# Two-layer graph network on one core: earlier store and reload of the degrees, their arithmetic inside the split loop, and selection fields prepared one step ahead

## The edit

The store of the degrees to the scratch moves ahead of the waits and reloads at the end of the first layer; its reload moves from the fourth to the second turn of the loop of x1 loads and transposed count loads. VectorE's copy, reciprocal and scalings of the reloaded degrees, and ScalarE's square root of them, move from behind the loop over the 20 tiles into it (after tiles 8, 12 and 14). GpSimd fills the selection fields one step ahead instead of two. Two pieces of table work on TensorE move to another place between the products with W0.

```diff
             sp.wait_ge(agg_ready, T - 1)
             store_x1(last, 0)
+            sp.wait_ge(deg_ready, 1)
+            sp.dma_start(deg_dram.rearrange("t p -> p t"), deg[:, 0:T], allow_slow_non_contiguous=True).then_inc(deg_out, 16)
             sp.wait_ge(win_lo, NQ)
...
                 load_x1(k)
                 load_first_parts(0, k)
                 if k == 1:
-                    sp.wait_ge(deg_ready, 1)
-                    sp.dma_start(deg_dram.rearrange("t p -> p t"), deg[:, 0:T],
-                                 allow_slow_non_contiguous=True).then_inc(deg_out, 16)
-                if k == 3:
                     sp.wait_ge(deg_out, 16)
                     flat = deg_dram.rearrange("t p -> (t p)")
                     sp.dma_start(deg[0:RW, T:2 * T], flat[0:N].rearrange("(t p) -> p t", p=RW),
...
             early_left(PQ - 1)
-            own_step(PRE_STEPS + 1, 1)
...
                     if r == 2:
-                        own_step(n + 2 + PRE_STEPS - PQ, q % 2)
+                        own_step(n + 1 + PRE_STEPS - PQ, (q + 1) % 2)
                     elif q % 2 == 0:
-                        own_step((QPT // 2) * td + q // 2 + 2 + QB // 2 + PRE_STEPS - PQ, q // 2 % 2)
+                        own_step((QPT // 2) * td + q // 2 + 1 + QB // 2 + PRE_STEPS - PQ, (q // 2 + 1) % 2)
...
-                if q % 2 == 0 and q < QPT - 2:
-                    own_step((QPT // 2) * td + q // 2 + 2 + QB // 2 + PRE_STEPS - PQ, q // 2 % 2,
-                             of=PRE_STEPS if q == QPT - 4 else None)
+                if q % 2 == 0:
+                    own_step((QPT // 2) * td + q // 2 + 1 + QB // 2 + PRE_STEPS - PQ, (q // 2 + 1) % 2,
+                             of=PRE_STEPS if q == QPT - 2 else None)
...
             for t in range(7, T):
                 split(t)
+                if t == 8:
+                    dve.wait_ge(degu_in, 16)
+                    nc.vector.tensor_copy(dinv[:, T:2 * T], deg[:, T:2 * T]).then_inc(degu_ready, 1)
                 if t == 11:
                     dve.wait_ge(std_ready, NG + 3)
                     scales(T - 1, T)
+                if t == 14:
+                    dve.wait_ge(dinv2_ready, 1)
+                    chain(nc.vector.reciprocal(dinv[:, T:2 * T], dinv[:, T:2 * T]))
+                    nc.vector.tensor_scalar(dinv_s[:], dinv[:, T:2 * T], 1.0 / C_DOWN, None, ALU.mult)
+                    chain(nc.vector.tensor_scalar(dinv_u[:], dinv[:, T:2 * T], unscale[:, 1:2], None, ALU.mult))
...
-            dve.wait_ge(degu_in, 16)
-            nc.vector.tensor_copy(dinv[:, T:2 * T], deg[:, T:2 * T]).then_inc(degu_ready, 1)
             norms(0, 0, T, (ct_hi_of,))
-            dve.wait_ge(dinv2_ready, 1)
-            chain(nc.vector.reciprocal(dinv[:, T:2 * T], dinv[:, T:2 * T]))
-            nc.vector.tensor_scalar(dinv_s[:], dinv[:, T:2 * T], 1.0 / C_DOWN, None, ALU.mult)
-            chain(nc.vector.tensor_scalar(dinv_u[:], dinv[:, T:2 * T], unscale[:, 1:2], None, ALU.mult))
...
                     act.activation(hpart(t, 0), h2_tmp(t), ACT.Copy).then_inc(hi2_ready, 1)
-
-            act.wait_ge(degu_ready, 1)
-            act.activation(dinv[:, T:2 * T], dinv[:, T:2 * T], ACT.Sqrt).then_inc(dinv2_ready, 1)
+                if t == 12:
+                    act.wait_ge(degu_ready, 1)
+                    act.activation(dinv[:, T:2 * T], dinv[:, T:2 * T], ACT.Sqrt).then_inc(dinv2_ready, 1)
+
             act.wait_ge(w_pow, 3)
...
-                    if w == -1 and k == 6:
+                    if w == -1 and k == 5:
                         pe.wait_ge(ranges_ready, 2)
                         spread_max(2, P, 3)
...
-                    if k == (7 if t == SELECT_AT else 5) and t in SCRATCH_AT:
+                    if k == 5 and t in SCRATCH_AT:
                         tables(t)
```

## The computation

```python
h = max(layernorm(x), 0)
x = x + segment_sum((h @ W0)[src] * edge_weight[:, None], dst, N)
h = max(layernorm(x), 0)
h2 = h @ W1.T + b                      # edges plus one self loop per node
row, col = (src, dst) with self loops
deg  = zeros(N).at[row].add(1.0)
norm = deg[row] ** -0.5 * deg[col] ** -0.5
x = x + segment_sum(norm[:, None] * h2[col], row, N)
```

## Where the time went without the edit

| what | value |
|---|---|
| median of 3 runs | 1454.0 us (1453.77 to 1455.78) |
| the profiled execution's own time | 1454.0 us |
| its span, granted clock | 1452.2 us, 0.996 |
| TensorE matmuls busy | 1409.8 us (97%) |
| VectorE busy | 914.0 us (63%) |
| ScalarE busy | 508.4 us (35%) |
| GpSimd busy | 465.3 us (32%) |
| hardware DMA queue | 137.43 MB, 44.3% of 16 engines |

### Profiler output for the unedited kernel

How to read it: one execution, slowest core, us unless ns; L and a number is a source line. 1 busy time by engine, 2 the same in 40 slices (tenths; PEclk the granted TensorE clock), 3 DMA queues, 4 the chain that set the end, 5 groups by cost and what they waited for, 6 DMA issues and landing times.

```text
span 1452.2 us, 23952 instructions
## 1 busy us (share of the span) xinstructions
PE 1409.8 (97%) x7586; PEld 844.2 (58%) x7587; DVE 914.0 (63%) x1818; ACT 508.4 (35%) x922; POOL 465.3 (32%) x851
## 2 busy tenths in 40 slices
PE   3999999999999999999999999879999999999999
PEld 2455555566667666666666665445456456456455
DVE  7897877827888966776876664772542542532532
ACT  7655655514545455554555434410000000000000
POOL 2256654515666755654655530000000000000000
PEclk9999999999999999999999999989999999999999
DMA  8305352352444545454536479919136037027002
GB/s 316 117 21 121 49 108 29 38 116 49 81 77 85 108 80 94 82 98 87 98 73 113 81 161 173 221 38 211 42 66 181 13 63 183 15 57 188 16 1 85
DMA packets 427819, 139.15 MB, mean 96 GB/s; under 512 B 397705, under 2 KB 409993, under 8 KB 427669
## 3 DMA queue, kind: packets, MB, share of 16 engines
q1 hardware_dynamic: 427669, 137.43, 44.3%
HBM read 53.46 MB, written 53.52 MB: 74 GB/s over the span
## 4 chain that ended last, share of the span: by engine, by line
PE 83%; issue 5%; SPq 4%; DVE 3%; POOL 2%; DMA 2%; ACT 1%; POOLq 0%; DVEq 0%; ACTq 0%
PE pair L1818 31%; PE pair L1906 20%; PE pair L1966 14%; PE pair L1705 11%; PE pair L1717 5%; SPq L587 3%; PE pair L1765 1%; PE pair L1688 1%; DVE own_w L1376 1%; DVE wmat L950 1%; DMA x_scratch<-xt 1%; SPq L592 1%; DMA slots<-c_scratch 1%; SPq L597 0%; DMA h<-in_x 0%
## 5 line engine op out<-in xcount | busy, mean ns | idle before, releaser
L1818 PE MATMUL pair<-h,area 128*128 128x512 f16 x2400 | 542.7, 379 | 0.0
L1818 PEld LDWEIGHTS pair<-h,area 128*128 128x128 f16 x2400 | 342.5, 146 | 147.6
L1906 PE MATMUL pair<-area,h 128*128 128x500 f16 x1600 | 340.0, 375 | 11.0 <-issue 11.0
L1906 PEld LDWEIGHTS pair<-area,h 128*128 128x128 f16 x1600 | 157.0, 98 | 193.2 <-issue 13.8
L789 POOL TENSOR_TENSOR deg_acc<-deg_acc,area 128x320 f32<-128x320 f32 x160 | 139.1, 869 | 246.8 <-DVE area L1130 244.8
L1966 PE MATMUL pair<-wmat,area 128*125 128x512 f16 x960 | 209.0, 379 | 0.0
L1639 ACT ACTIVATE area<-pair,sc 128x500 f16<-128x500 f32 x40 | 27.1, 677 | 444.4 <-PE pair L1906 444.4
L1436 ACT ACTIVATE area<-pair 128x320 f32<-128x320 f32 x160 | 70.1, 438 | 302.2 <-PE pair L1717 297.1
L1966 PEld LDWEIGHTS pair<-wmat,area 128*125 128x125 f16 x960 | 130.7, 137 | 75.5
L794 POOL TENSOR_TENSOR aux<-area,aux 128x320 f16<-128x320 f32 x144 | 147.8, 1027 | 0.0
L1443 ACT ACTIVATE aux<-area 128x320 f16<-128x320 f32 x144 | 126.5, 878 | 2.5 <-DVE area L1130 2.1
(11 more groups left out here) (210 smaller groups left out, 1268.3 us busy)
## 6 DMA issues: line engine op xcount, KB each, us to landing
c_scratch<-aux SPq DMA_DIRECT2D x72, 320.0 KB, 4.7
xt<-in_x SPq DMA_DIRECT2D x19, 512.0 KB, 3.6
x_scratch<-xt SPq DMA_DIRECT2D x19, 512.0 KB, 4.8
xt<-x_scratch SPq DMA_DIRECT2D x20, 448.0 KB
out_x<-xt SPq DMA_DIRECT2D x19, 448.0 KB
h<-x_scratch SPq DMA_DIRECT2D x4, 2048.0 KB, 8.4
h<-in_x SPq DMA_DIRECT2D x5, 1024.0 KB, 6.2
h<-in_L_gnn_W SPq DMA_DIRECT2D x4, 1024.0 KB, 11.1
```

The source lines that it names most:

```text
L1818: last = pe.matmul(sum_pair(e)[:, half * H:(half + 1) * H], wts(e)[:, q, :, k], hpart(k, r)[:, half * H:(half + 1) * H], start=k == q == r ...
L1906: ins = pe.matmul(sums_of(c, f), hpart(k, q)[:, f * P:(f + 1) * P], counts, start=first and q == 0, stop=last and q == 1, skip_group_check ...
```

## Measured

New time over old: 1.0063, so slower.

The change made the kernel slower: 1463.8 us (1461.97 to 1464.52, 6 runs) against 1454.12 us before, ratio 1.0063 with a 95% interval of 1.0052 to 1.0074. The profiled execution has a span of 1460.2 us against 1452.2, so the two traces account for 8.0 of the 9.7 us between the medians.

What follows compares the result with a forecast made beforehand. The prediction took TensorE's idle stretch behind the first sums, set by the reload queue, as the one reachable bound: -1.5 us for the queue, +2.5 for the late start, so +1, 1455.0 us; range 1449 to 1461; faster 0.28, same 0.38, slower 0.34.

Steps and rivals of the forecast that it cites:

- outer cases: Passage to second layer: 1461 us if new idle lowers the clock and issue comes in full; 1449 if the store drains faster.
- keep their lead: Dense stage: selection fields stay early enough with one step less, GpSimd being 32% busy and TensorE hardly waiting; no cost.
- The store of the degrees costs about 14 us of transfer and the change only moves it: Reload queue, end of first layer: slow draining loses about 14 us of transfer, now ahead of the first reload.
- TensorE's first sums of the second layer start late, by 5.7 us: Start of second layer: first x1 rows land about 14 us later, so sums start near 891 instead of 885.3 us.
- What follows the sums: Behind the second layer's first sums: they end near 946 us, TensorE resumes between 949 and 954; whole passage +1 us.
- second term: Passage to second layer: +2.5 us for the late start, with the remaining issue time behind sums ending near 946 us.
- The table work only changes places: TensorE's table work between the products with W0: moving it was given no cost or gain.

## Review

### Why the prediction was wrong

The prediction gave 1455.0 us, with 1449 and 1461 us as its outer cases; the kernel took 1463.8. The main cause of the measured loss is the shorter lead of the selection fields on GpSimd: VectorE then waits for them, TensorE waits for VectorE, and the part of the dense stage with two rows of windows a step takes 207.8 us instead of 198.2. With the fields two steps ahead again, and all else of the change kept, the kernel took 1453.55 us; with that shortening alone in the kernel before it took 1463.23 us, against 1454.8 in the same comparison.

**The fields "keep their lead" (wrong, and the step that decided).** The prediction put the shorter lead at nothing. It argued from GpSimd's 32% busy share and from TensorE's lack of waits; measured, this step alone cost 8.4 us. The share is that of the whole span; from 360 to 560 us GpSimd was busy 131.1 of 200 us before, 66%. And no share says when the copies come. Here is one step of the changed kernel in the timeline of GpSimd (POOL) and VectorE (DVE) (start us, us, instruction, [idle before, releaser]):

```profile
461.15 0.87 POOL L787 TENSOR_TENSOR deg_acc<-deg_acc,area 128x320 f32<-128x320 f32 x1 [2.34 <-DVE area L1127]
461.49 0.71 DVE L1131 TENSOR_TENSOR area<-area 128x320 f16<-128x320 f16 x1
461.98 1.01 POOL L792 TENSOR_TENSOR aux<-area,aux 128x320 f16<-128x320 f32 x1
...
462.95 0.20 POOL L780 COPY fbuf<-area 128x32 f16 x1
463.09 0.20 POOL L781 COPY fbuf<-own_w 128x32 f16 x1
...
463.33 0.32 DVE L1058 TENSOR_TENSOR slots<-iota_r,fbuf 128x320 f16<-128x320 f16 x1 [1.12 <-POOL fbuf L781]
```

VectorE releases GpSimd at 461.07 (L1127) and is itself through with its step at 462.20. GpSimd first adds the counts and subtracts, and only then copies the fields of the next step, done at 463.29, 2.2 us after its release. Such waits, of up to 1.2 us, stand ahead of 36 of the 53 steps between 330 and 560 us. With two steps of lead the copies stood in the same slot of GpSimd's program but for the step behind the next, so this delay was hidden. Nor does it stay hidden below TensorE, as it closes a loop between GpSimd and VectorE. Here is one turn of it, with TensorE's matmuls of the one-hot rows (L1717); lines between are left out:

```profile
478.48 0.33 DVE L1058 TENSOR_TENSOR slots<-iota_r,fbuf 128x320 f16<-128x320 f16 x1 [1.14 <-POOL fbuf L781]
...
479.79 0.18 DVE L1127 TENSOR_TENSOR area<-area 128x16 f32<-128x16 f32 x1
...
479.93 0.59 PE L1717 MATMUL pair<-slots 128*128 128x120 f16 x8 [0.35 <-DVE slots L1064]
480.06 0.86 POOL L787 TENSOR_TENSOR deg_acc<-deg_acc,area 128x320 f32<-128x320 f32 x1 [1.61 <-DVE area L1127]
...
480.88 1.04 POOL L792 TENSOR_TENSOR aux<-area,aux 128x320 f16<-128x320 f32 x1
...
482.01 0.20 POOL L781 COPY fbuf<-own_w 128x32 f16 x1
...
482.24 0.33 DVE L1058 TENSOR_TENSOR slots<-iota_r,fbuf 128x320 f16<-128x320 f16 x1 [1.14 <-POOL fbuf L781]
```

VectorE needs 1.5 us from its first comparison until it releases GpSimd, and GpSimd 2.2 us until the next fields are there: 3.76 us a turn. TensorE needs only 3.2 to 3.5 us for a step with 13 or 14 dense matmuls, and 5.8 us for the one with 25 that begins a tile. Behind that long step VectorE is ahead for three steps; then TensorE runs at the pace of the loop. The last four of the eight steps of a tile took 15.0 us (468.7 to 483.7) and 13.4 before (460.1 to 473.5). These 1.6 us are what a tile grew by. In the four-row part, with half as many steps, nothing is lost.

In the kernel before, the step that answers to the one at 461 us shows a cost that the change did remove:

```profile
453.41 1.02 POOL L794 TENSOR_TENSOR aux<-area,aux 128x320 f16<-128x320 f32 x1
453.64 0.97 DVE L1061 TENSOR_TENSOR slots<-iota_r,fbuf 128x320 f16<-128x320 f16 x1
454.54 0.69 DVE L1063 TENSOR_TENSOR slots<-iota_r,fbuf 128x1024 f16<-128x1024 f16 x1
454.62 0.68 POOL L783 COPY fbuf<-own_w 128x32 f16 x1
```

A comparison of VectorE that falls beside GpSimd's subtraction takes 0.97 us instead of 0.32, and a copy of GpSimd that falls beside a comparison of VectorE 0.68 instead of 0.20. The change frees the comparison of it (614 to 345 ns on average, 33.1 to 18.3 us in all between 330 and 560 us), but that time lay beside TensorE's work and was worth nothing, while the waits of 41 us that replaced it held TensorE up. The Trainium skill, "SBUF — State Buffer", section "SBUF: two separate sides", says that VectorE with two SBUF inputs and a GpSimd operation that reads SBUF take a shared port pair exclusively, the one that starts first for its whole instruction. The trace agrees in the order of the ends: the comparison with two inputs ends at 454.61, some 0.2 us after the subtraction, which began before it and ended at 454.43. The copy that begins at 454.62 ends at 455.30, just behind the comparison that began before it and ends at 455.23. It doesn't fit to the tenth, as a comparison alone takes 0.32 us and not 0.2.

**The store of the degrees costs about 14 us of transfer and the change only moves it (right).** It took 16.7 us to land after the change and 18.7 before, for 10 KB, and the DMA engines moved 30 GB/s from 880 to 888 us while it drained. The first rows of x1, now issued behind it, came 14.9 us later, counted from the end of the dense products. The Trainium skill, "DMA: Bandwidth & Descriptors", section "Why small descriptors are slow (HBM only)", puts a fixed overhead on every packet. The store writes 2560 single values of 4 bytes, and this trace agrees in kind: it took 16.7 us to land, where loads of 2048 KB of rows took 9.6 (median).

**TensorE's first sums of the second layer start late, by 5.7 us (right: 6.0 us).** They need the first rows of x1, which were forecast 14 us later and came 14.9 us later.

**What follows the sums (wrong, +1 us forecast for the whole passage, 3.9 us less measured).** The forecast had two terms. The first was 1.5 us back from the queue of reloads, at whose end the second parts of the counts land. Counted from the end of the dense products, they landed 0.5 us sooner in the changed kernel, not sooner with only the store, reload and arithmetic of the degrees moved, and 2.0 us sooner with the store alone moved. So the store's new place alone gives about what was forecast, and in the whole change little of it was left. The second term was 2.5 us lost, since the 7.9 us of issue that followed the landing before would come partly behind sums that end later. With only the store, reload and arithmetic of the degrees moved, the first sums ended at 947.7 us, and TensorE went on 0.9 us later, at 948.5, instead of at 950.5 before. Most of the issue time behind the landing passed while the sums still ran. From the landing to TensorE's next matmul it was 7.9 to 8.0 us where TensorE already stood waiting (before the change and in two other kernels), but 5.9 to 6.1 us where the sums ended some 5 us behind the landing. The last section has what the traces show of it; the cause stays open. So the second term was a gain of 2.0 us, not a loss of 2.5. One term was missing and gave another 1.7 us. Before, the granted clock behind the 11.0 us of idle was 0.89, and the 64 matmuls there took 15.39 us; with 0.7 us of idle ahead of them it was 1.00, and they took 13.67 us, 1.7 us less. The first sums themselves took 2.1 us more behind the new wait (56.25 us at a clock of 0.96, 54.14 before at 1.00), for which the forecast had 1 us of stalls; this is already in their end at 947.7. As a whole the idle time of 11.0 us became 6.0 in front and 0.7 behind. With only the store, reload and arithmetic of the degrees moved the kernel took 1449.04 us, 5.0 less than the kernel before in the same comparison. With the store alone moved it took 1450.08 us, 4.7 less in its comparison.

**"The table work only changes places" (wrong, small).** TensorE now comes to the selection matmuls of the table at 170.3 us instead of 173.2, before VectorE has their input, and waits 2.0 us. Nothing behind it starts sooner for that. With this move alone the kernel took 1456.88 us against 1454.0, at the edge of what can be told from nothing (ratio 1.0001 to 1.0024).

The parts of the change, each alone in the kernel before (degrees -5.0, table +2.9, lead +8.4 us by medians), add to +6.3 us, and the whole is +9.7. The intervals of the parts are wide enough for that (up to 3 us each), and the traces add up to 7.8 of 8.0 us, so no further cause is seen, but one of 1 or 2 us isn't excluded. The other small move on TensorE, of the maximum's transposition in the first stage, was not run by itself.

### What to carry to other kernels

A lead between two engines is not covered by low busy shares: write down when the producer is released, what stands ahead of the item in its program, and when the consumer asks for it, and compare these within one period. Here the producer needed 2.2 us from its release where the consumer asked after 1.1, and both together needed 3.8 us a step where TensorE needed 3.2 to 3.5. When a slow transfer has to go through a shared queue, ask which wait each place lengthens: ahead of all reloads, the store of the degrees delayed the start of the sums by 6.0 us, yet that was cheaper than the 11.0 us of idle in the middle.

### What was not expected of the hardware

Between its first sums and the matmuls behind them stands a branch over 320 matmuls with the second parts of the counts, and TensorE skipped it. It resumed 7.9 us after the landing for which it stood waiting (942.6 to 950.5 us), and 7.9 and 8.0 us in the two other kernels where it stood waiting. Where its own work ended 5.0 to 5.4 us behind the landing (three kernels), it resumed 5.9 to 6.1 us after the landing, so only 0.7 to 1.1 us of that time was idle. Where it ended 9.0 us behind (the changed kernel with the fields two steps ahead again), 0.2 us was idle. In the six kernels with 0.7 us of idle or more, the instruction queue moves one packet (0.02 MB) 2.3 to 2.9 us before TensorE resumes. That is 5.1 to 5.6 us after the landing where TensorE stood waiting, and 3.3 to 3.6 us after it where the sums still ran. So the difference of 2 us lies ahead of this packet. That the packet carries the code behind the branch, and that TensorE waits for it, is likely but not shown.

Between 330 and 560 us a comparison of VectorE took 753 ns on average where GpSimd copied the fields ahead of its subtraction, so that the two ran side by side. It took 614 in the kernel before and 345 in the changed one. The three kernels took 1458.0, 1454 and 1463.8 us: the fastest was not the one with the shortest instruction.
